# A transposing transfer requested ahead of three weight loads

## The diff under test

SyncE's share of the end of stage a takes an argument, which it runs between its two parts; the three loads that stood ahead of it are now that argument. The order of the requests was: blocks 1 to 3 of the weights, transposing transfer of tile 31, store of tile 30, store of tile 31. It is now: transposing transfer of tile 31, store of tile 30, blocks 1 to 3, store of tile 31. Each of these keeps its own waits: the transfer waits for `h_q` of tile 31 and the products of tile 30, the store for the finished tile 30.

```diff
@@ phase_a, SyncE @@
-        def final():
+        def final(fill):
             body(Tile(0, NT))
+            fill()
             store(Tile(0, NT - 1))
         end.sync = final
@@ phase_b, SyncE @@
         sp.wait_ge(of_a.stored[1], 16)
         load_weights(0)
         body(before)
-        for k in range(1, 4):
-            load_weights(k)
-        of_a.sync()
+        of_a.sync(lambda: [load_weights(k) for k in range(1, 4)])
```

## What the kernel has to compute

```python
# layer 0: layer norm, plus a row made of the condition
out = (x - mean) * rsqrt(var + EPS) * weight + bias + tanh(cond @ lin_w.T + lin_b)
x = out * weight + bias
# layer 1: gated MLP, its hidden values and second matrix quantized
h = x * ((cond @ norm_w.T + 1.0) * rsqrt(mean(x * x) + EPS))
val, gate = split(h @ up_w.T)                     # 512 -> 2 x 2048
h = val * gelu(gate)
x = act_quant(h) @ weight_quant(down_w).T + x     # 2048 -> 512
# layer 2: an adapter whose matrices are generated from the condition
x = x + relu(x @ Wd_b + bd) @ Wu_b + bu
# layer 3: attention (16 heads) and SwiGLU, each after a modulated RMS norm
q, k, v = (split(ada(x) @ W.T) for W in (W_q, W_k, W_v))
x = x + a_alpha * (softmax(scale * q @ k.T) @ v @ W_o.T)
x = x + f_alpha * ((silu(ada(x) @ gate_w.T) * (ada(x) @ hidden_w.T)) @ out_w.T + out_b)
```

## The kernel as it stood

| | |
|---|---|
| median of 3 runs | 2771.17 us (2768.12 to 2771.66) |
| the profiled execution | 2773.2 us, span 2771.4 us |
| mean granted clock of TensorE | 0.982 |
| TensorE busy (PE) | 2678.0 us, 97% of the span |
| VectorE / ScalarE / GpSimd busy | 44% / 37% / 26% |
| share of the chain that ended last | PE 92%, DMA 2%, DVE 2% |
| of which the transfer into `a_hq_t` | 1% |

### Profiler output for the unedited kernel

How to read it: one execution, slowest core, us unless ns; L and a number is a source line. 1 busy time by engine, 2 the same in 40 slices (tenths; PEclk the granted TensorE clock), 3 DMA queues, 4 the chain that set the end, 5 groups by cost and what they waited for, 6 DMA issues and landing times.

```text
span 2771.4 us, 36698 instructions
## 1 busy us (share of the span) xinstructions
PE 2678.0 (97%) x13296; PEld 2065.8 (75%) x13296; DVE 1228.4 (44%) x2035; ACT 1026.5 (37%) x1915; POOL 709.0 (26%) x698
## 2 busy tenths in 40 slices
PE   4899999999999969999999998999999999999998
PEld 3676767767677747777777776888888888888887
DVE  3743343443434457777777773322222222222222
ACT  3122222222221156666666664423232323333321
POOL 1111121111212134444444442212112111212112
PEclk7999999999999989999999998999999999999999
DMA  6456666566663231121121123221212212121221
GB/s 252 111 139 162 171 154 171 138 164 172 154 170 82 54 129 58 58 71 62 57 72 61 57 71 124 69 65 50 80 55 67 66 57 76 46 80 47 88 68 46
DMA packets 293236, 268.33 MB, mean 97 GB/s; under 512 B 210353, under 2 KB 210353, under 8 KB 291185
## 3 DMA queue, kind: packets, MB, share of 16 engines
q1 hardware_dynamic: 292704, 265.82, 33.4%
q10 hardware_dynamic: 400, 0.72, 0.1%
HBM read 207.57 MB, written 42.14 MB: 90 GB/s over the span
## 4 chain that ended last, share of the span: by engine, by line
PE 92%; DVE 2%; DMA 2%; ACT 1%; issue 1%; POOL 1%; SPq 0%; DVEq 0%; ACTq 0%; POOLq 0%
PE bank L135 26%; PE bank L137 25%; PE bank L136 25%; PE bank L1104 4%; PE bank L691 4%; PE bank L679 2%; PE bank L1142 1%; PE bank L1163 1%; PE bank L1179 1%; DMA c_d_raw<-in_out_t 1%; PE bank L1601 1%; DMA a_hq_t<-a_h_q 1%; PE bank L669 0%; DMA a_early_feature_w<-in_feature_w 0%; DVE a_up_lo L516 0%
## 5 line engine op out<-in xcount | busy, mean ns | idle before, releaser
L135 PE MATMUL bank<-a_up_hi,a_h_hi 128*128 128x512 f32 x1024 | 416.7, 407 | 8.9 <-DVE a_h_lo L541 3.7
L135 PE MATMUL bank<-c_u_hi,c_w_hi 128*128 128x512 f32 x1024 | 403.8, 394 | 0.0
L137 PE MATMUL bank<-c_u_hi,c_w_lo 128*128 128x512 f32 x1024 | 401.2, 392 | 0.0
L137 PE MATMUL bank<-a_up_hi,a_h_lo 128*128 128x512 f32 x1024 | 401.2, 392 | 0.0
L136 PE MATMUL bank<-c_u_lo,c_w_hi 128*128 128x512 f32 x1024 | 401.1, 392 | 0.0
L136 PE MATMUL bank<-a_up_lo,a_h_hi 128*128 128x512 f32 x1024 | 400.4, 391 | 0.0
L1502 DVE TENSOR_TENSOR c_prod<-bank,c_prod 128x512 f32<-128x512 f32 x128 | 88.6, 692 | 642.3 <-PE bank L137 642.3
L1384 POOL TENSOR_TENSOR c_d_lo<-c_d_raw,c_d_hi 128x512 fp32r<-128x512 f32 x128 | 164.8, 1288 | 780.3 <-ACT c_d_hi L1428 780.3
L523 DVE TENSOR_TENSOR a_hidden<-bank,a_hidden 128x512 f32<-128x512 f32 x128 | 88.5, 691 | 472.1 <-PE bank L137 472.1
L135 PEld LDWEIGHTS bank<-a_up_hi,a_h_hi 128*128 128x128 f32 x1024 | 193.5, 189 | 103.7 <-issue 53.7
L395 ACT ACTIVATE a_hidden<-bank 128x512 f32<-128x512 f32 x128 | 76.5, 598 | 438.1 <-PE bank L137 426.9
(11 more groups left out here) (188 smaller groups left out, 4586.9 us busy)
## 6 DMA issues: line engine op xcount, KB each, us to landing
a_ring<-in_gen_t SPq DMA_DIRECT2D x128, 512.0 KB, 4.6
c_d_raw<-in_out_t SPq DMA_DIRECT2D x128, 256.0 KB, 2.9
gen_dram<-a_stage SPq DMA_DIRECT2D x128, 128.0 KB, 5.0
a_x<-in_x SPq DMA_DIRECT2D x32, 256.0 KB, 4.4
a_raw_up_raw<-in_up_t SPq DMA_DIRECT2D x4, 2048.0 KB, 19.8
x_dram<-a_x SPq DMA_DIRECT2D x32, 256.0 KB, 3.0
b_first_adapter<-gen_dram SPq DMA_DIRECT2D x16, 512.0 KB, 3.8
b_adapter<-gen_dram SPq DMA_DIRECT2D x16, 512.0 KB, 3.9
```

The lines of the kernel that those rows point to most:

```text
L135: nc.tensor.matmul(out, a[0], b[0], start=first, stop=False)
L137: return nc.tensor.matmul(out, a[1], b[0], start=False, stop=last)
```

## Timing with the edit

Change in run time: -0.29%.

| | before | after |
|---|---|---|
| median of 8 runs, us | 2772.06 (2768.12 to 2773.11) | 2762.91 (2762.09 to 2766.31) |
| ratio, 95% interval | | 0.9971 (0.9960 to 0.9982) |
| profiled span, us | 2771.4 | 2761.5 |
| mean granted clock | 0.982 | 0.985 |

The change makes the kernel 0.29% faster, about 8 us, and the interval excludes no change. In this profiled execution stage a ended 1.2 us later than in the one of before, so instants of the two traces are compared by their distance from the request of the last transposing transfer: 971.91 before, 973.11 after.

The account below looks back on a forecast made before the run. The prediction took TensorE's wait for the last tile's transposing transfer, queued behind three weight blocks, as the bound at the stage boundary. 2771.2 less 9.5 gave 2761.7 us, range 2757 to 2768; up to 2 us of clock was not summed.

Parts of the forecast that it names:

- What bounds that moment: First-to-second stage boundary: TensorE idles 12.13 us for the last tile's transfer, behind three weight blocks, DMA engines full (348 and 362 GB/s).
- The size of the shorter wait: At the stage boundary: the transfer lands at 976 to 977, and the products start 9 to 9.5 us earlier.
- mostly moved by 975: Ahead of the transfer stay the first block, one tile and its adapter, about 2 MB, mostly moved by 975.
- the transfer's own time behind them: After the 2 MB ahead, mostly moved by 975, the last tile's transfer lands at 976 to 977.
- The clock: Last tile's products, at 0.50 granted clock: TensorE may keep its clock after shorter idling, saving up to 2 us more.
- The cost: Three blocks requested some 6 us later, last landing near 985; ScalarE's splitting wants the third near 988: little slack, no wait.
- The sum: Whole kernel: 2771.2 less 9.5 gives 2761.7 us.
- The strongest way to the other side: Stage boundary: first block holds the transfer as before, weights land near 993 to 995, about 2774 us; slower had chance 0.03.

## Afterwards

### Why the time fell, and where the prediction held

The main cause: at the end of the first stage the transposing transfer of the last tile's activations was requested behind three blocks of weights (3 MB), and all of TensorE's work waited for it. With those blocks behind it the first product on the transferred data starts 6.8 us after the request instead of 14.0 us, 7.2 us sooner. That is about what 3 MB take at the 415 to 434 GB/s that the DMA engines moved (7.2 to 7.6 us). With one block fewer ahead, the wait fell by 2.5 us, a third of it; with nothing large under way it was 4.3 us.

**What bounds that moment.** The prediction put it on the transfer, with the DMA engines full of earlier bytes. Right: the time until the earlier bytes had moved fell from 10.6 to 3.4 us, and the 3.4 us behind it stayed.

**The size of the shorter wait.** The prediction had the transfer land 4 to 5 us after its request, since the 2 MB left ahead would be "mostly moved by 975", 3 us after the request. The earlier bytes were moved 3.4 us after it, nearly as said. The mis-sized term is the transfer's own time behind them: the prediction left 1 to 2 us for it, and it took 3.4, of which 1.4 us passed at 129 GB/s and 2.0 us moved the bulk at 318. So the gain was 7.2 us and not 9 to 9.5. The trace of before had the same 3.4 us (1.4 at 88 GB/s, 2.0 at 325), from the fall of the rate at 982.5 to the first product at 985.9.

**The clock.** It also had up to 2 us from TensorE keeping its clock for the last tile's products. They took 5.60 us after and 5.62 before: nothing there. But in the first tiles of the second stage TensorE had run at its lower level twice before (0.59 and 0.61 granted in two stretches) and kept the full clock after the change, and a fixed point in the third tile of that stage (eight matmuls of its adapter, 47 us behind the request before) came 10.2 us sooner, 3.0 more than the wait gives. A run of the old order with 52 extra products, whose results nothing uses, kept TensorE busy in the wait: with the wait as long as ever, the last tile's products took 3.63 us and the same point came 4.7 us sooner. From a transposition in the second tile to that point TensorE needs 22.1 us in the changed kernel and in this run, where its clock stayed at 2.4 GHz (1.00 granted), and 25.1 us in the kernel before, where 0.86 was granted in the mean; its waits for others are 5.0 us in all three. So the 3.0 us are the clock. Why the clock stayed in the changed kernel isn't settled: with the wait of the changed kernel filled in the same way, the products were 2.0 us faster, but the clock fell to 0.68 some 8 us behind them, the way from that transposition to the fixed point took 25.1 us again, the point came 0.9 us later, and the median was 2763.2 us, no gain.

**The cost.** The prediction said that the later blocks would cost no wait. They were requested 5.5 us after the transfer's request (the prediction had about 3), yet ScalarE split them in one piece of 5.50 us and waited for none. Right in kind. How near the limit is was seen with the first block, a tile and its adapter requested behind the transfer too: the wait fell to 4.3 us, but ScalarE waited 7.4 us for blocks, the fixed point came 4.3 us later than with the change, and the kernel took 2764.6 us.

**The sum.** A gain of 9.5 us was forecast, all of it from the wait, for 2761.7 us; the medians differ by 9.2 (2762.91 us), and the ratio gives 8 us, with an interval of 5 to 11. That it came out so near is luck: 2.3 us too much for the wait met a clock term of up to 3 us that the sum did not hold and that was expected elsewhere and at most as 2. These 3.0 us and the 10.2 are of one execution of each kernel; the executions of the kernel before spread over 9 us, so how much of the clock's part is in the medians isn't shown. The strongest way to the other side, that the first block would hold the transfer as long as before, did not come true.

**What makes the transfer wait** is less its place in a queue than the bytes under way. With the three blocks requested by ScalarE on its own queue, 4.8 us ahead of the transfer (3.0 before), the wait was 14.1 us and the time unchanged (ratio 0.9998). With nothing but 256 KB ahead in its queue and all four blocks on the other, it was still 12.2 us. In 1.1 us near the end of the blocks, the transfer's packets of under 512 B took turns, 56 against 56, with packets of about 8 KB; in the first 4.7 us of the wait its queue moved only 26 packets, and why is open. The change helps because the blocks are requested in time after the transfer, once its request is through.

### What to carry to other kernels

A transfer of small packets on which everything waits should be requested before large loads start, not merely on another queue; put large loads behind it only as far as their own reader has slack, which is read from whether the first instruction on them waits. A saving of a few microseconds at a stage boundary can be worth more or less by about 3 us with the clock that TensorE is granted behind it, so compare the traces at a fixed point some tiles further on, and don't count the clock in advance.

### What the runs showed of the hardware

In these runs the request of a transposing transfer held its queue until nearly all that was requested before it had moved: 1.66 us with little under way, 4.79 in the changed kernel, 9.48 with one block less than before, 11.97 before. The bytes can be on the other queue: 8.14 us with all four blocks there, 12.11 with three. Requests behind it in its queue wait as long. From its end to the first product on the data it is another 2.0 us, but 2.65 in the shortest case and 4.0 with all blocks on the other queue.

The DMA engines, busy with loads from memory, moved 415 GB/s over 10.6 us of the kernel before, and 434 from 974 to 978:

```profile
974.00:978.00 4.00, 0.00 (x0) 0.00 (x0) 0.50 (x1) 2.52 (x4) 2.13 (x3) 0.79 1.04 434
```

The Trainium skill (DMA: Bandwidth & Descriptors, section "Specifications") gives 435 GB/s as the ceiling of the fabric, and no stretch here is above it. It gives about 358 GB/s as the limit of memory for each core, half of 716; the one core that this kernel uses had more, and here the measurement decides.

VectorE's subtraction for `b_ada_lo` took 2.84 us in the run with the transfer first of all, against 0.69 before, and GpSimd's addition on 128x1024 beside it 4.50 against 2.36. That addition began at 984.27 beside VectorE's subtraction for `b_wt_lo`, which took its usual 2.29 us; `b_ada_lo` began at 986.47 and ended at 989.31, 0.5 us after the addition had ended. The rows look as if the two engines took turns. The Trainium skill (GPSIMD Engine Reference, section "1. Specifications") says that the two share their interfaces to memory on the chip and contend when VectorE reads two inputs from there, as both subtractions do. This overlap, with the late adapter that brought it about, may be part of what that order lost; no run took it apart.
